# Expert stage of an audio tower: weight low parts on VectorE, activation rounding on ScalarE, down products one step later

**Profile.** How to read it: one execution, slowest core, us unless ns; L and a number is a source line. 1 busy time by engine, 2 the same in 40 slices (tenths; PEclk the granted TensorE clock), 3 DMA queues, 4 the chain that set the end, 5 groups by cost and what they waited for, 6 DMA issues and landing times. The chain is left out here.

```text
span 1564.1 us, 19229 instructions
## 1 busy us (share of the span) xinstructions
PE 1166.5 (75%) x5948; PEld 890.9 (57%) x5948; DVE 1241.0 (79%) x2137; ACT 412.8 (26%) x713; POOL 849.2 (54%) x634
## 2 busy tenths in 40 slices
PE   8999958878745677667775372588988889889885
PEld 6888845555521222222221261488988889889884
DVE  3666665799985999999998787498898888888862
ACT  2333313555550000000000231334333333343330
POOL 0000000122137999999998663577777677677661
PEclk9999968989887999999999575699889889888897
DMA  3232220101015211222200312255545545455432
GB/s 101 82 89 85 82 74 7 41 34 67 34 60 96 41 21 20 40 40 40 41 7 9 99 64 105 94 182 167 174 130 161 165 144 161 142 166 158 124 100 68
DMA packets 131982, 137.47 MB, mean 88 GB/s; under 512 B 56292, under 2 KB 116328, under 8 KB 131816
## 3 DMA queue, kind: packets, MB, share of 16 engines
q1 hardware_dynamic: 114408, 122.85, 25.5%
q0 software_dynamic: 8832, 12.06, 4.3%
q10 hardware_dynamic: 8704, 2.10, 0.9%
HBM read 113.65 MB, written 25.43 MB: 89 GB/s over the span
## 5 line engine op out<-in xcount | busy, mean ns | idle before, releaser
L1623 POOL TENSOR_TENSOR ffn_w<-raw,ffn_w 128x2048 fp32r<-128x2048 f32 x45 | 242.7, 5394 | 77.3 <-ACT ffn_w L1718 76.9
L1682 PE MATMUL ps_ffn<-ffn_xT,ffn_w 128*128 128x256 f32 x2208 | 278.4, 286 | 5.8 <-DVE ffn_hid_f L1767 4.4
L1682 PEld LDWEIGHTS ps_ffn<-ffn_xT,ffn_w 128*128 128x128 f32 x2208 | 272.1, 195 | 6.4 <-DVE ffn_hid_f L1767 4.6
L1693 PE MATMUL ps_ffn<-ffn_w,ffn_hid 128*128 128x256 f32 x1104 | 184.0, 343 | 78.2 <-issue 76.1
L1693 PEld LDWEIGHTS ps_ffn<-ffn_w,ffn_hid 128*128 128x128 f32 x1104 | 179.9, 253 | 82.2 <-issue 82.2
L1000 PE MATMUL ps_scan<-scan_outer,ident 128*128 128x512 f32 x256 | 140.9, 633 | 100.7 <-DVE scan_outer L1012 100.7
L1030 DVE TENSOR_TENSOR scan_prod<-ps_scan,scan_vec 128x1024 f32<-128x1024 f32 x128 | 155.3, 1213 | 6.6 <-PE ps_scan L1000 6.6
L1773 DVE TENSOR_TENSOR ffn_hid<-ffn_hid_f,ffn_hid 128x512 fp32r<-128x512 f32 x92 | 157.3, 1710 | 3.2
L1000 PEld LDWEIGHTS ps_scan<-scan_outer,ident 128*128 128x128 f32 x256 | 43.0, 193 | 188.4 <-DVE scan_outer L1012 182.9
L1729 ACT ACTIVATE ffn_silu<-ps_ffn 128x512 f32<-128x512 f32 x92 | 54.9, 597 | 348.9 <-PE ps_ffn L1682 348.9
L997 PE MATMUL ps_scan<-scan_kv,ident 128*128 128x512 f32 x256 | 139.5, 627 | 3.2 <-POOL scan_kv L954 0.4
(11 more groups left out here) (287 smaller groups left out, 2084.2 us busy)
## 6 DMA issues: line engine op xcount, KB each, us to landing
raw<-in_w SPq DMA_DIRECT2D x69, 1024.0 KB, 5.3
scan_vec<-scan_rows SPq DMA_DIRECT2D x28, 320.0 KB, 7.0
tok_xT_in<-in_xT SPq DMA_DIRECT2D x32, 256.0 KB, 2.8
tok_x_in<-in_x SPq DMA_DIRECT2D x32, 256.0 KB, 2.7
scan_rows<-mix_scan SPq DMA_DIRECT2D x8, 768.0 KB, 3.6
scan_rows<-mix_v_raw SPq DMA_DIRECT2D x8, 256.0 KB, 2.1
scan_rows<-mix_scan SPq DMA_DIRECT2D x8, 256.0 KB, 2.2
y_rows<-scan_y ACTq DMA_DIRECT2D x32, 64.0 KB, 4.7
```

What stands on the lines that cost most here:

```text
L1623: pool.tensor_tensor(parts[n][:, par, LO], raw[n][:], parts[n][:, par, HI], ALU.subtract).then_inc(lo_done[n], 1)
L1682: last = pe.matmul(ps_up[:, g % 2, f % GF, m * NT:(m + 1) * NT], w[:, par, a, k, f * P:(f + 1) * P], xT[:, par, b, k, :], start=(k == 0 an ...
L1693: last = pe.matmul(ps_y[:, t, :], hid[:, a, f, t * P:(t + 1) * P], w2[:, par, b, f, :], start=(f == 0 and q == 0), stop=(f == FC - 1 and q ...
```

**Old kernel.**

| what | value |
|---|---|
| median of three runs | 1569.49 us |
| span of the profiled execution | 1564.1 us |
| PE busy, whole span | 1166.5 us (75%) |
| DVE busy | 1241.0 us (79%) |
| ACT busy | 412.8 us (26%) |
| POOL busy | 849.2 us (54%) |
| L1623 POOL low parts of w1, w2, x45 | 242.7 us busy, mean 5394 ns |
| L1718 ACT high parts of the weights, x69 | 129.1 us busy, mean 1904 ns |
| L1767 DVE gate x SiLU, x92 | 63.1 us busy, mean 686 ns |
| L1773 DVE low part of the activations, x92 | 157.3 us busy, mean 1710 ns |
| L1729 ACT SiLU, x92 | 54.9 us busy, mean 597 ns |
| first and last down group on PE start at | 1027.71 us and 1539.92 us |

**Computes.**

```python
# x: 2048 tokens x 256; 8 experts, each token goes to 2 of them with weights mult
logits = x @ gate_w
mult, sel = _sparse_mixer_routing(logits)
w = jnp.sum(mult[:, :, None] * (sel[:, :, None] == jnp.arange(E)[None, None, :]), axis=1)
h = jax.nn.silu(jnp.einsum('th,ehf->etf', x, w1)) * jnp.einsum('th,ehf->etf', x, w3)   # f = 1024
out = jnp.einsum('etf,efh,te->th', h, w2, w)
...
h = h + _L0_ffn_ref(_layernorm(h, axis=-1), ...)
```

**Change tried.** GpSimd no longer subtracts. VectorE makes the low parts of all three weight matrices. ScalarE rounds the high part of the activations (`hid_hi`), VectorE only subtracts for the low part (`hid_lo`). `hid` has two buffers by turn. The down group of the turn before moves behind up group 1 and the transposes. The weights are loaded and split in the order w3, w1, w2. GpSimd asks for a gather before the scatter of the turn before, each through a small semaphore (`gather_asked`, `add_asked`) of its own, and `row_in` is set at the start of the turn.

```diff
--- before.py
+++ after.py
@@ -1071,7 +1071,7 @@
 def load_expert(sp, d, c, j, split=None):
 
     x = sp.value_load(c.turn_expert[0:1, bass.ds(j, 1)], min_val=0, max_val=EXPERTS - 1)
-    for n, name in enumerate(("w1", "w3", "w2")):
+    for n, name in ((1, "w3"), (0, "w1"), (2, "w2")):
         if split:
             sp.wait_ge(split[n], j)
         sp.dma_start(c.raw[n][:], d[name][bass.ds(x, 1)].rearrange("o (k p) f -> p (o k) f", p=P)).then_inc(c.raw_in[n], 16)
@@ -1565,7 +1565,7 @@
         xT = sb("xT", [P, 2, HL, KC, NT], F32R)
         silu = sb("silu", [P, 2, GF, NT])
         hid_f = sb("hid_f", [P, 2, GF, NT])
-        hid = sb("hid", [P, HL, FC, NT], F32R)
+        hid = sb("hid", [P, 2, HL, FC, NT], F32R)
         y_out = [sb(f"y_out{i}{t}", [P, E]) for i in range(2) for t in range(TT)]
         row_in, row_out = sb("row_in", [P, 2, TT], U32), sb("row_out", [P, 2, TT], U32)
         weight = sb("weight", [P, 2, TT])
@@ -1580,6 +1580,7 @@
         added = [sem("added0"), sem("added1")]
         row_in_set, xt_done, x_hi_done, x_lo_done = (sem(n) for n in ("row_in_set", "xt_done", "x_hi_done", "x_lo_done"))
         up_done, silu_done, hid_f_done, hid_ready = (sem(n) for n in ("up_done", "silu_done", "hid_f_done", "hid_ready"))
+        hid_hi_done, gather_asked, add_asked = (sem(n) for n in ("hid_hi_done", "gather_asked", "add_asked"))
         down_done, y_ready, copied, link = (sem(n) for n in ("down_done", "y_ready", "copied", "dve_link"))
         block = ctx.enter_context(nc.Block())
         parts = (w1, w3, w2)
@@ -1617,15 +1618,11 @@
 
         @block.gpsimd
         def _(pool):
-            def split_lo(n, j, par):
-
-                pool.wait_ge(hi_done[n], j + 1)
-                pool.tensor_tensor(parts[n][:, par, LO], raw[n][:], parts[n][:, par, HI], ALU.subtract).then_inc(lo_done[n], 1)
-
             def gather(j, par, word=0):
                 pool.wait_ge(row_in_set, j + 1)
                 wait(pool, xt_done, j - 1)
-                pool.tensor_tensor(words[:, word, par:par + 1], c.ident[:, 0:1], c.ident[:, 0:1], ALU.mult)
+                wait(pool, gather_asked, j)
+                pool.tensor_tensor(words[:, word, par:par + 1], c.ident[:, 0:1], c.ident[:, 0:1], ALU.mult).then_inc(gather_asked, 1)
                 for t in range(TT):
                     pool.indirect_dma_start(x_in[par * TT + t][:], None, d["xn_rows"],
                                             bass.IndirectOffsetOnAxis(ap=row_in[:, par, t:t + 1], axis=0)
@@ -1635,24 +1632,20 @@
                 pool.wait_ge(y_ready, j + 1)
 
                 wait(pool, added[1 - par], 16 * TT * (half + par))
-                pool.tensor_tensor(words[:, 1, par:par + 1], c.ident[:, 0:1], c.ident[:, 0:1], ALU.mult)
+                wait(pool, add_asked, j)
+                pool.tensor_tensor(words[:, 1, par:par + 1], c.ident[:, 0:1], c.ident[:, 0:1], ALU.mult).then_inc(add_asked, 1)
                 for t in range(TT):
                     pool.indirect_dma_start(d["sum_rows"], bass.IndirectOffsetOnAxis(ap=row_out[:, par, t:t + 1], axis=0),
                                             y_out[par * TT + t][:], None, compute_op=ALU.add).then_inc(added[par], 16)
 
             def step(j, half, par):
-                if is_turn(j + 1):
-                    split_lo(W1, j + 1, 1 - par)
+                if is_turn(j + 2):
+                    gather(j + 2, par)
                 if not isinstance(j, int) or j > 0:
                     add(j - 1, half + par - 1, 1 - par)
-                if is_turn(j + 2):
-                    gather(j + 2, par)
-                if is_turn(j + 1):
-                    split_lo(W2, j + 1, 1 - par)
 
             for j in range(2):
                 gather(j, j, word=2)
-            split_lo(W2, 0, 0)
             turns(pool, step)
             add(TURNS_X - 1, (TURNS_X - 1) // 2, (TURNS_X - 1) % 2)
 
@@ -1690,17 +1683,17 @@
                 for t in range(TT):
                     for f in range(FC):
                         for q, (a, b) in enumerate(PASSES):
-                            last = pe.matmul(ps_y[:, t, :], hid[:, a, f, t * P:(t + 1) * P], w2[:, par, b, f, :],
+                            last = pe.matmul(ps_y[:, t, :], hid[:, par, a, f, t * P:(t + 1) * P], w2[:, par, b, f, :],
                                              start=(f == 0 and q == 0), stop=(f == FC - 1 and q == 2))
                 last.then_inc(down_done, 1)
 
             def step(j, half, par):
                 up(j, par, 0)
-                if not isinstance(j, int) or j > 0:
-                    down(j - 1, 1 - par)
                 up(j, par, 1)
                 if is_turn(j + 1):
                     transposes(j + 1, half + par, 1 - par)
+                if not isinstance(j, int) or j > 0:
+                    down(j - 1, 1 - par)
                 for g in range(2, G):
                     up(j, par, g)
 
@@ -1728,20 +1721,30 @@
                     act.wait_ge(hid_f_done, n - 1)
                 act.activation(silu[:, g % 2], ps_up[:, g % 2, :, 0:NT], ACT.Silu, bias=0.0).then_inc(silu_done, 1)
 
+            def hid_hi(j, par, g):
+                at = slice(g * GF, (g + 1) * GF)
+                act.wait_ge(hid_f_done, j * G + g + 1)
+                wait(act, down_done, j - 1)
+                act.copy(hid[:, par, HI, at], hid_f[:, g % 2]).then_inc(hid_hi_done, 1)
+
             def step(j, half, par):
                 silus(j, 0)
                 if is_turn(j + 1):
                     split_hi(W3, j + 1, 1 - par)
+                hid_hi(j, par, 0)
+                silus(j, 1)
+                if is_turn(j + 1):
                     split_hi(W1, j + 1, 1 - par)
-                silus(j, 1)
+                hid_hi(j, par, 1)
                 if is_turn(j + 1):
                     x_hi(j + 1, 1 - par)
                     split_hi(W2, j + 1, 1 - par)
-                silus(j, 2)
-                silus(j, 3)
-
+                for g in (2, 3):
+                    silus(j, g)
+                    hid_hi(j, par, g)
+
+            split_hi(W3, 0, 0)
             split_hi(W1, 0, 0)
-            split_hi(W3, 0, 0)
             x_hi(0, 0)
             split_hi(W2, 0, 0)
             turns(act, step)
@@ -1766,11 +1769,10 @@
                 dve.wait_ge(silu_done, j * G + g + 1)
                 dve.tensor_tensor(hid_f[:, g % 2], ps_up[:, g % 2, :, NT:2 * NT], silu[:, g % 2], ALU.mult).then_inc(hid_f_done, 1)
 
-            def split_hid(j, g):
+            def hid_lo(j, par, g):
                 at = slice(g * GF, (g + 1) * GF)
-                dve.wait_ge(hid_f_done, j * G + g + 1)
-                chain(dve.tensor_copy(hid[:, HI, at], hid_f[:, g % 2]))
-                dve.tensor_tensor(hid[:, LO, at], hid_f[:, g % 2], hid[:, HI, at], ALU.subtract).then_inc(hid_ready, 1)
+                dve.wait_ge(hid_hi_done, j * G + g + 1)
+                dve.tensor_tensor(hid[:, par, LO, at], hid_f[:, g % 2], hid[:, par, HI, at], ALU.subtract).then_inc(hid_ready, 1)
 
             def results(j, half, par):
 
@@ -1783,29 +1785,34 @@
                 last.then_inc(y_ready, 1)
 
             def step(j, half, par):
+                if is_turn(j + 2):
+                    set_rows_in(j + 2, par)
                 gate_up(j, 0)
                 if is_turn(j + 1):
                     split_lo(W3, j + 1, 1 - par)
-                if is_turn(j + 2):
-                    set_rows_in(j + 2, par)
+                hid_lo(j, par, 0)
+                gate_up(j, 1)
+                if is_turn(j + 1):
+                    split_lo(W1, j + 1, 1 - par)
+                hid_lo(j, par, 1)
+                if is_turn(j + 1):
+                    x_lo(j + 1, 1 - par)
                 if not isinstance(j, int) or j > 0:
                     results(j - 1, half + par - 1, 1 - par)
-                split_hid(j, 0)
-                gate_up(j, 1)
-                split_hid(j, 1)
                 if is_turn(j + 1):
-                    x_lo(j + 1, 1 - par)
+                    split_lo(W2, j + 1, 1 - par)
                 for g in (2, 3):
                     gate_up(j, g)
-                    split_hid(j, g)
+                    hid_lo(j, par, g)
 
             for j in range(2):
                 set_rows_in(j, j)
 
+            split_lo(W3, 0, 0)
             split_lo(W1, 0, 0)
-            split_lo(W3, 0, 0)
             x_lo(0, 0)
-            turns(dve, step, chain, 2 * (G + 1))
+            split_lo(W2, 0, 0)
+            turns(dve, step, chain, 2)
             j = TURNS_X - 1
             results(j, j // 2, j % 2)
```

**Estimate beforehand.** TensorE was to stay the limit: 22 turns between the first and last down group, 23.3 us each, would lose 5.3 each, 117 us; with 9 us given back for waits, about 1462 us, range 1446 to 1508.

**Effect.** The edit saved 8.2% of the run time.

The changed kernel takes 1440.3 us (median of four, 1437.56 to 1442.18), the kernel before 1569.51 us beside it. The ratio is 0.9177, 95% interval 0.9159 to 0.9196: 129 us less.

What follows compares the result with a forecast made beforehand.

Steps and rivals of the forecast that it cites:

- The main cause: Expert stage: GpSimd's 4.58 us subtraction stretches a VectorE low part from 0.69 to 5.58 us, so the down group waits 3.57.
- The clock: Down group: 8.3 us at granted clock 0.67, 5.9 at the up rate; with the lower clock kept, about 1506 us total.
- the 9 us for waits: Expert loop: 9 us of the 117 us gain given back for short waits that remain.
- The turn was put at 18.0 us: TensorE per turn of the expert loop: 12 us for up products and transposes plus 5.9 for 48 down products.
- The last interval: End of the expert loop: counted among the 22 turns between first and last down group, each 5.3 us shorter.
- The forecast's way to a slower kernel: VectorE in the expert loop: subtractions between in-order waits form a 24.5 us turn, time about 1596; chance of slower 0.03.

**Why the prediction was right in its cause and too small in its size.**

**What was predicted.** The down group waited 3.6 us in each turn because GpSimd's subtraction held VectorE up; without it TensorE would be the limit, and without the hole the down group would keep the full clock; 22 turns of 18.0 us and 9 us of remaining waits gave 1462 us (range 1446 to 1508; 1506 if the down group kept its lower clock). Measured were 1440.3 us, below the range.

**The main cause was named rightly.** With only the two subtractions moved from GpSimd to VectorE, and nothing else of the change but two semaphores that keep GpSimd's own writes in order, the kernel took 1448.7 us against 1571.2 us of the kernel before. From the first transposes of the expert stage to the end, the profiled executions took 564.9 us before (1564.1 - 999.24), 440.4 with that part alone (1448.2 - 1007.77) and 435.9 after the whole change (1437.8 - 1001.93): 124.4 of the 129.0 us come from this part. The mechanism is the hold-up. A low part of the activations had a median of 693 ns and a maximum of 5,672 ns before, and a maximum of 694 ns once GpSimd subtracted nothing. In the kernel before 19 of the 92 low parts ran beside a subtraction of GpSimd, and each of the 19 took 5.47 to 5.67 us. The hole ahead of the down group at 1309.75 us was not a wait for the weights: GpSimd's subtraction had ended at 1307.29 us (1302.71 + 4.58), and the last low part, which had queued behind the one that was held, ended at 1309.64:

```profile
1308.95 0.69 DVE L1773 TENSOR_TENSOR ffn_hid<-ffn_hid_f,ffn_hid 128x512 fp32r<-128x512 f32 x1
```

**What holds VectorE up.** The gate product is also a two-input operation on 128x512 elements, but takes one input from PSUM. In the changed kernel with the subtractions back on GpSimd, 20 of the 92 gate products ran at least in part beside a subtraction and none took more than 692 ns, while all 41 low parts that did, with both inputs in SBUF, took 4.09 to 8.55 us. The Trainium skill, "SBUF — State Buffer", section "Who interferes with whom", states that a VectorE instruction with two SBUF inputs contends with a GpSimd instruction that reads SBUF, and that one with a single SBUF input outside the two-port modes does not. By the gate products and the low parts the trace agrees.

Two inputs are not the whole of it. In the kernel before, VectorE's copy of 128x2 elements, with one input in SBUF, stood beside GpSimd's other subtraction in every turn of the loop and took 4.54 us where it takes 0.16 us otherwise:

```profile
1312.36 4.55 DVE L1763 COPY ffn_row_in<-token_at 128x2 uint32 x1
```

Three roundings of activation groups that began inside a subtraction took 3.20 to 4.52 us, with a median of 0.43 for all 92. In which mode VectorE ran these, no run shows. The held copy cost TensorE nothing: VectorE waited for the down group behind it (42.5 us in 22 turns).

**The order of the work was worth little beside it.** The rest of the change (the later down group, the second buffer, the rounding on ScalarE, the order of loads and gathers) brought another 4.6 us (440.4 to 435.9) once VectorE ran freely: a turn of 17.71 instead of 17.93 us. By the medians it is 8.4 us (1448.7 to 1440.3), and between the two profiled executions 10.4, of which 5.8 stood already ahead of the expert stage, in code that is the same in both. With the subtractions back on GpSimd and these parts kept, the kernel took 1509.8 us, 61 us below the kernel before. So they do hide about half of what the hold-up costs, and there is next to nothing left for them when there is none. The two halves do not add up: 122 and 61 us alone, 129 together. The last 0.22 us a turn went in the up groups and transposes, 12.10 us with the down group at its old place (1252.45 to 1264.55) and 11.88 with it at the new one, while the down group took 5.83 in both; why was not isolated. VectorE was busy 15.4 of 17.9 us in the turn without these parts, and 13.7 of 17.7 with them.

**The clock went the way it was forecast.** The down groups fell from 184.0 to 137.9 us of busy time, 46 of the 129 us. Their granted clock rose from 0.67 to 1.00 where the hole ahead of them had gone. When a wait for an unused load was put ahead of the down group in the changed kernel, with no subtraction on GpSimd, holes of 2.4 to 3.1 us brought them to 167.3 us, with a clock of 0.76 in the down group at 1254.00 us. So the lower clock came with the hole and not with the work beside it, though not with every hole: there 3 of 23 down groups kept the full clock, and in the kernel before one kept it behind a hole of 3.46 us. The Trainium skill, "TensorE: Matmul & The Clock Gate", section "What's actually happening", says that the gate passes fewer pulses after the array was idle and that its state is one of two, 1.2 or 2.4 GHz. The trace agrees: of the window with 0.67, the part from 1309.70 to 1315.00 us has 0.50, which is 1.2 GHz, with 24 matmuls in 5.3 us, and the part from 1315.30 to 1318.00 has 1.00, with 25 in 2.7 us.

**The steps that failed are terms of the sum, each in the same direction.** The chief one is the 9 us for waits, which had no row behind it. From the first to the last down group the forecast was 22 x 18.0 + 9 = 405 us; it was 386.1 us (1029.02 to 1415.16).

- 9 us were given back for short waits that would remain. Inside the loop there were none: TensorE was busy for 212.6 of 212.6 us. The only one left ahead of a down group was 2.83 us at the very end, inside the last interval below. The low end of the range was 5.7 us too high, so this term alone is enough to put the time outside it.
- The turn was put at 18.0 us: 12.00 for 96 up products and 4 transposes, from a window of the kernel before, and 5.9 for the down group. It was 17.71: 11.88 and 5.83. For the order of work before the change the price was nearly right: with only the subtractions moved the turn took 17.93 us. The other 0.22 us went with the rest of the change, and the sum had no term for that; its cause stays open. 22 x 0.29 = 6.4 us.
- The last interval was counted as a whole turn. It runs from the down group at 1400.65 to the one at 1415.16 and holds two up groups, a wait of 2.83 us and no transposes: 14.5 us and not a turn of 17.7, 3.2 us less.

9 + 6.4 + 3.2 = 18.6 of the 19 us. The last down group gave 1.5 us more (7.47 to 5.98). The remainder of the 21.7 us, about 1 us, is smaller than differences in the stages that the change does not touch: a first instruction of the second stage started at 229.8, 230.2, 230.3, 232.6 and 234.6 us in the five profiled executions of this study.

**The forecast's way to a slower kernel** was VectorE as a chain longer than a turn, 24.5 us. It did not come: VectorE was busy 13.7 us a turn (163.94 / 12), and ScalarE 10.7 (127.80 / 12), beside forecasts of 14.5 and 10.5, and TensorE waited for neither inside the loop.

**What to carry to other kernels.**

Look at the minimum, median and maximum of an operation that runs many times: a maximum eight times the median, in step with an operation of another engine, points to a hold-up and not to work, and moving the other engine's work may even lower the busy time of the engine that takes it over (here by 96 us with that move alone). Price a hole in TensorE with the slower clock behind it: the holes were 75 us and the slower down groups another 46. Where the sum leaves an engine with room on both sides, do not give back time for waits that no row shows, and count the first and last turn of a pipeline by themselves.

**What the runs showed of the hardware that was not expected.**

- The length of a hole did not alone decide the clock behind it. In one execution, with the subtractions back on GpSimd, holes of 2.58 us stood ahead of a down group of 7.29 us and of one of 5.98 us; in the kernel before, a hole of 3.46 us stood ahead of one of 5.99 us and most holes of 3.57 to 3.68 us ahead of ones of 8.3 us; a hole of 2.83 us ended the changed kernel and its down group took 5.98 us, while 2.65 us ended the kernel before and its down group took 7.47 us.
- The clock need not fall while TensorE stands still. In the changed kernel with a wait put ahead of the down group, the granted clock was 1.00 in the hole (1251.20 to 1253.90 us) and in the first part of the down group (1254.00 to 1255.20), then 0.50 (1255.60 to 1258.60), then 1.00 again (1259.00 to 1261.20). In the kernel before it fell inside the hole: 1.00 from 1306.20 to 1308.20 us, 0.50 from 1308.50 to 1309.70, ahead of the down group at 1309.75.
- A held-up VectorE instruction can show a start ahead of the GpSimd instruction that holds it: 1254.57 and 1255.21 us, with ends at 1260.90 and 1260.34. The 6.33 us are read here as a start, a wait and about 0.6 us of work (1260.34 to 1260.90); the trace does not show the wait by itself.
- The hold-up went the other way too. A GpSimd subtraction of 128x2048 elements took 4.58 us in one place and 6.33 us in another of the kernel before, where a VectorE subtraction of 2.28 us, begun 0.39 us earlier, ran at its start (1310.16 and 1310.55 us).
